# A fused retention and mixture-of-experts kernel: output projection in split halves, packed router, reordered first and eighth steps

## What was changed

- The output projection of pairs 1 to 6 becomes a split product: ScalarE copies `yT` into a high part (`y_top`), VectorE forms the low part (`y_rest`), and `w_o` gets high and low parts (`wo_s`) once. Pairs 0 and 7 stay plain float32.
- The router multiplies both parts of its weights in one matmul of 16 columns: 4 matmuls for a pair in place of 6; VectorE adds the two halves where it copied before.
- Head: the projections of pair 0 begin with the high parts; pair 1's gate projection comes in two halves, one in another bank; `v_project` of pair 2 moves into step 1; group norm of pair 0 goes ahead of the last mask product, the subtractions for the later weights go behind it; statistics of pair 0 are taken in halves at once; pair 2's projections use two tensors.
- Eighth and ninth step: `x1_lo` before `variance`, x1 transposes before the transposes of ret, squares later, y transposes and output later by one product, `expert_lo(2, 5)` earlier, `rows_lo(0)` ahead of the last shared sum.
- Slots: the expert's number is loaded into a register once for a slot, ahead of time, in place of twice.

Cut to its core:

```diff
+            if t == 2:
+                return duo[2 + s // 2][:, s % 2, :]
             return duo[3][:, s % 2, :]
+        def gate_bank(t, k):
+            return duo[2][:, 1, :] if t == 1 else duo[1][:, k, :]
...
+        def in_parts(a):
+            return 1 <= a < PAIRS - 1
...
+            def y_top(a):
+                for k in range(KT):
+                    act.wait_ge(sig.yT_ok, KT * a + k + 1)
+                    nc.scalar.activation(yT_hi[:, k, :], yT[:, k, :], ACT.Copy).then_inc(sig.yT_top, 1)
...
-                    squared(a)
+                    if t not in (2, PAIRS):
+                        squared(a)
                 if has(f):
                     x1_hi(f)
+                    if t in (2, PAIRS):
+                        squared(a)
                     if t == PAIRS:
                         expert_hi(0)
...
-                if has(t + 1):
+                if has(t + 1) and t != 1:
                     x_hi(t + 1)
                 if t == 1:
-                    for j in range(6):
+                    for j in range(2):
+                        off_diagonal(t, j)
+                    gate_act(t, [1])
+                    for j in range(2, 6):
                         off_diagonal(t, j)
                     ret_copy(t, 0)
+                    x_hi(t + 1)
...
+                    if in_parts(a):
+                        y_top(a)
...
+            def second_x_lo():
+                for k in range(KT):
+                    pool.wait_ge(sig.xT_hi, KT + k + 1)
+                    nc.gpsimd.tensor_tensor(xT_of(1)[:, 1, k, :], x_in[:, k, :], f32(xT_of(1)[:, 0, k, :]), ALU.subtract)\
+                        .then_inc(sig.xT_lo, 1)
             def group_rstd(a):
                 pool.wait_ge(sig.var_ok, 2 * a + 2)
                     norm_scales(f)
                 if has(t):
                     turn(t, 0)
+                    if t == 0:
+                        second_x_lo()
...
+            def y_rest(a):
+                for k in range(KT):
+                    dve.wait_ge(sig.yT_top, KT * (a - 1) + k + 1)
+                    nc.vector.tensor_tensor(yT_lo[:, k, :], yT[:, k, :], f32(yT_hi[:, k, :]), ALU.subtract)\
+                        .then_inc(sig.yT_rest, 1)
...
-                expert_lo(2, 5)
...
-                nc.vector.tensor_copy(logits[:, :, :], x1_duo(p)[:, 1, 0:TILES * EXPERTS].rearrange("p (q e) -> p q e", e=EXPERTS))\
+                parts = x1_duo(p)[:, 1, 0:2 * TILES * EXPERTS].rearrange("p (q h e) -> p q h e", h=2, e=EXPERTS)
+                nc.vector.tensor_reduce(logits[:, :, :], parts.rearrange("p q h e -> p q e h"), X, ALU.add)\
...
                 if t == 2:
                     products(t, 0)
-                    statistics(f)
                     products(t, 1)
-                    moments(f)
                 elif has(a):
                     masked(a, 0)
                     if has(f):
                     products(t, 3)
                     swap(t, 0)
                     swap(t, 1)
-                    v_biased(t)
+                    if t != 2:
+                        v_biased(t)
                 if t == 1:
                     variance(a)
-                    for n in range(4):
-                        masked(t, n)
-                    later_weights_lo()
+                    masked(t, 0)
+                    masked(t, 1)
+                    masked(t, 2)
+                    group_norm(a)
+                    masked(t, 3)
                 elif t == PAIRS:
+                    x1_lo(f)
                     variance(a)
-                    x1_lo(f)
                     expert_lo(0, 3)
                 elif has(a):
                     x1_lo(f)
                     shared_product(f, 0)
                     if t < PAIRS:
                         choose(f)
-                    shared_product(f, 1)
+                        shared_product(f, 1)
                     group_norm(a)
                     if t == PAIRS:
+                        shared_product(f, 1)
                         choose(f)
                         gated(a)
                     shared_product(f, 2)
                     shared_product(f, 3)
                     if t == PAIRS:
                         expert_lo(1, 4)
+                        expert_lo(2, 5)
                 if t == 1:
-                    group_norm(a)
+                    shared_weights_lo()
                 if has(a) and t < PAIRS:
                     gated(a)
+                if t == 1:
+                    v_biased(t + 1)
+                    later_weights_lo()
+                if in_parts(a):
+                    y_rest(a)
                 if has(f):
                     shared_sum(f, 0)
                     if t == PAIRS:
                         shared_sum(f, 1)
                     if t == PAIRS:
                         plan_early()
-                if has(a) and t < PAIRS:
+                if t == 1:
+                    output_sum(a, [0])
+                    statistics(a, [0, 1])
+                    output_sum(a, [1])
+                    statistics(a, [2, 3])
+                    moments(a)
+                elif has(a) and t < PAIRS:
                     output_sum(a)
...
+            rows_lo(0)
             shared_sum(PAIRS - 1, 1)
-            rows_lo(0)
...
+                if t == 0:
+                    pe.wait_ge(sig.xT_hi, KT)
+                    pe.wait_ge(sig.w_hi, g + 1)
+                    for n, (a, b) in enumerate(PASSES):
+                        if n == 1:
+                            pe.wait_ge(sig.xT_lo, KT)
+                        if n == 2:
+                            pe.wait_ge(sig.w_lo, g + 1)
+                        for k in range(KT):
+                            last = mm(q_k_bank(t, s), wqk[:, side, a, k, P * g:P * (g + 1)], xT_of(t)[:, b, k, :],
+                                      start=n + k == 0, stop=n == len(PASSES) - 1 and k == KT - 1)
+                    last.then_inc(sig.qk_ps, 1)
+                    return
                 pe.wait_ge(sig.xT_lo, KT * (t + 1))
-                if t == 0:
-                    pe.wait_ge(sig.w_lo, g + 1)
+                if t == 2:
+                    pe.wait_ge(sig.retT_ok, 2 * t)
+                    if s > 1:
+                        pe.wait_ge(sig.z_ok, s - 1)
...
-            def gate_project(t):
+            def gate_project(t, parts=range(KT)):
                 if t == 0:
                     pe.wait_ge(sig.w_lo, 3)
-                for n in range(KT):
-                    three(duo[1][:, n, :], lambda part, k: wvg[:, part, k, D + P * n:D + P * (n + 1)],
+                for n in parts:
+                    if t == 1:
+                        pe.wait_ge(sig.retT_ok, 2)
+                        pe.wait_ge(sig.gate_ok, KT + n)
+                    three(gate_bank(t, n), lambda part, k: wvg[:, part, k, D + P * n:D + P * (n + 1)],
...
-                three(x1_duo(f)[0:EXPERTS, 0, :], lambda part, k: wr[:, part, k, :],
-                      lambda part, k: x1T[:, part, k, :], KT).then_inc(sig.lgT_ps, 1)
+                for k in range(KT):
+                    for part in range(2):
+                        last = mm(x1_duo(f)[0:2 * EXPERTS, 0, :], wr[:, k, :, :].rearrange("p h e -> p (h e)"),
+                                  x1T[:, part, k, :], start=k + part == 0, stop=k + part == KT)
+                last.then_inc(sig.lgT_ps, 1)
...
+                if in_parts(a):
+                    pe.wait_ge(sig.yT_rest, KT * a)
+                    if a == 1:
+                        pe.wait_ge(sig.w_lo, 7)
                 for q in range(TILES):
-                    for k in range(KT):
-                        last = mm(duo[3][:, q // 2, D * (q % 2):D * (q % 2 + 1)], yT[:, k, q * P:(q + 1) * P],
-                                  wo[:, k, :], start=(k == 0), stop=(k == KT - 1))
+                    if in_parts(a):
+                        halves = (yT_hi, yT_lo)
+                        last = three(duo[3][:, q // 2, D * (q % 2):D * (q % 2 + 1)],
+                                     lambda part, k: halves[part][:, k, q * P:(q + 1) * P],
+                                     lambda part, k: wo_s[:, part, k, :], KT)
+                    else:
+                        for k in range(KT):
+                            last = mm(duo[3][:, q // 2, D * (q % 2):D * (q % 2 + 1)], yT[:, k, q * P:(q + 1) * P],
+                                      wo[:, k, :], start=(k == 0), stop=(k == KT - 1))
                     if q % 2:
                         last.then_inc(sig.o_ps, 1)
+            def expert_of(s):
+                pe.wait_ge(sig.plan_ok, 2 if s < EARLY else 4)
+                return pe.value_load(slot_ei[0:1, one(s)], min_val=0, max_val=EXPERTS - 1)
...
-                if has(t):
+                if has(t) and t != 2:
                     v_project(t)
+                if t in (2, PAIRS):
+                    x1_transposes(f)
                 if has(a):
                     ret_transposes(a)
-                if has(f) and t <= PAIRS:
```

(84 more changed lines are left out.)

26 lines of the change are left out of this document (10 added, 16 removed).

## The computation

```python
# x: 16 sequences x 256 tokens x 256
q, k, v, g = (x @ w + b for w, b in ((w_q, b_q), (w_k, b_k), (w_v, b_v), (w_g, b_g)))
q, k = theta_shift(q), theta_shift(k)                       # 8 heads of 32
ret = (q @ k.T / scale * decay_mask) @ v                    # per head
ret = group_norm(ret) * gn_weight + gn_bias                 # per head
x1 = layernorm(x + (silu(g) * ret) @ w_o + b_o)
logits = x1 @ router_w.T                                    # 8 experts, the best one is taken
routed = expert(x1 * sigmoid(best logit))                   # 256 -> 2*512 -> 256, SiLU gate
shared = (silu(x1 @ shared_gate_w) * (x1 @ shared_up_w)) @ shared_down_w
out = layernorm(x1 + shared + routed)
```

## Where the time went without the edit

| | before |
|---|---|
| time, median of 3 (range) | 630.55 us (630.29 to 630.74) |
| the profiled execution's own time | 629.26 us |
| its span | 627.3 us |
| TensorE matmul (PE) busy | 579.0 us, 92% of the span |
| VectorE (DVE) busy | 366.6 us, 58% |
| ScalarE (ACT) busy | 202.8 us, 32% |
| GpSimd (POOL) busy | 298.3 us, 48% |
| mean granted TensorE clock | 0.971 |

### Profiler output for the unedited kernel

One profiled execution on the slowest core, in us unless ns is written; L12 is line 12 of the kernel. 1 busy time (PEld: TensorE's weight loads), 2 busy tenths in 40 slices (PEclk: granted clock), 3 DMA queues, 4 the chain that ended last, 5 costly groups with the idle time before them and its releaser, 6 DMA issues. The chain is left out here.

```text
span 627.3 us, 10897 instructions
## 1 busy us (share of the span) xinstructions
PE 579.0 (92%) x3590; PEld 466.5 (74%) x3590; DVE 366.6 (58%) x789; ACT 202.8 (32%) x365; POOL 298.3 (48%) x310
## 2 busy tenths in 40 slices
PE   5896799999999999999999789889999999999991
PEld 4673578788788778778777477678888888888870
DVE  4785484776875864964855466726644444444441
ACT  3323042342342341341421744123333333333320
POOL 0325076176184193282383417515676555555532
PEclk9798799999999999999999899989999999999996
DMA  7900010320312202201281405542243222222200
GB/s 265 317 4 2 33 68 2 68 68 14 61 62 39 69 30 67 68 3 34 69 334 35 135 0 136 172 150 77 76 77 81 78 83 82 78 76 77 76 33 18
DMA packets 36997, 50.47 MB, mean 80 GB/s; under 512 B 10528, under 2 KB 29472, under 8 KB 36800
## 3 DMA queue, kind: packets, MB, share of 16 engines
q1 hardware_dynamic: 27696, 31.24, 16.3%
q0 software_dynamic: 6048, 15.39, 8.4%
q10 hardware_dynamic: 3200, 3.15, 1.5%
HBM read 36.21 MB, written 13.96 MB: 80 GB/s over the span
## 5 line engine op out<-in xcount | busy, mean ns | idle before, releaser
L1332 PE MATMUL duo<-w_gu_hi,xsT 128*128 x312 | 107.3, 405 | 2.7 <-issue 2.7
L1332 PE MATMUL duo<-x1T,wsgu 128*128 128x512 f32 x384 | 94.0, 397 | 1.2 <-DVE hT L962 1.2
L1332 PEld LDWEIGHTS duo<-x1T,wsgu 128*128 128x128 f32 x384 | 71.5, 189 | 17.3 <-DVE hT L962 1.7
L1282 DVE SCALAR_TENSOR_TENSOR eh<-duo,seat,e_act 128x512 f32<-128x512 f32 x39 | 29.3, 751 | 80.8 <-PE duo L1332 80.8
L1626 PE MATMUL duo<-w_dn,ehT 128*128 x312 | 73.8, 379 | 1.6 <-ACT ehT L713 1.6
L731 POOL TENSOR_TENSOR turned<-turned,swapped 128x1024 f32<-128x1024 f32 x16 | 38.4, 2420 | 73.8 <-DVE swapped L902 73.8
L1332 PEld LDWEIGHTS duo<-w_gu_hi,xsT 128*128 128x128 f32 x312 | 59.4, 190 | 14.7 <-issue 3.4
L842 POOL DMA_INDIRECT out_rows<-of,seat x39 | 39.8, 1019 | 55.3 <-DVE of L1301 53.2
L1626 PEld LDWEIGHTS duo<-w_dn,ehT 128*128 128x128 f32 x312 | 56.2, 190 | 8.0 <-issue 1.8
L1332 PE MATMUL duo<-w_gu,xsT 128*128 x156 | 61.6, 395 | 0.0
L543 ACT ACTIVATE sims<-duo 128x256 f32<-128x256 f32 x64 | 21.3, 382 | 113.0 <-PE duo L1368 113.0
(11 more groups left out here) (150 smaller groups left out, 990.6 us busy)
## 6 DMA issues: line engine op xcount, KB each, us to landing
w_gu<-L_ffn_gate_up_proj SPq DMA_DIRECT2D x8, 1024.0 KB, 8.7
x_in<-x_t SPq DMA_DIRECT2D x8, 512.0 KB, 6.0
x_res<-L_attn_x SPq DMA_DIRECT2D x8, 512.0 KB, 4.3
xz_d<-zs SPq DMA_DIRECT2D x8, 512.0 KB, 5.1
xz_d<-x SPq DMA_DIRECT2D x7, 512.0 KB, 5.0
w_dn<-L_ffn_down_proj SPq DMA_DIRECT2D x4, 512.0 KB, 5.9
w_dn<-L_ffn_down_proj ACTq DMA_DIRECT2D x4, 512.0 KB, 12.2
rot<-rotation SPq DMA_DIRECT2D x1, 1024.0 KB, 7.9
```

The lines of the kernel that those rows point to most:

```text
L1282: nc.vector.scalar_tensor_tensor(out=eh[:, :], in0=duo[s % 2][:, 1, :], scalar=f32(seat[:, s, :])[:, 2:3], in1=e_act[:, :], op0=ALU.mult, ...
L1332: last = mm(out_, left(a, k), right(b, k), start=start and k == 0 and n == 0, stop=stop and k == kt - 1 and n == len(PASSES) - 1)
```

## Expected

The prediction took the matrix engine (TensorE) to bound the kernel. It summed 6 us (steady part), 8 us (head) and 4.5 us (eighth step and hand-over) to 18.5 us saved, so 612 us, range 606.5 to 619.5.

## Measured

The kernel now needs 4.7% less time.

| | before | after |
|---|---|---|
| time, median | 630.42 us | 600.06 us (599.61 to 600.24, four runs) |
| ratio | | 0.9527, 95% interval 0.9501 to 0.9553: faster |
| the profiled execution's own time | 629.26 us | 600.01 us |
| its span | 627.3 us | 598.0 us |
| PE busy | 579.0 us | 564.2 us, 94% |

What follows compares the result with a forecast made beforehand.

Steps and rivals of the forecast that it cites:

- the steady part: Steps with hardly a TensorE gap: split output projections save 3.4 us, shorter routers 4 us; 6 of 7.4 us counted.
- The new chain over ScalarE and VectorE: Strongest way to end slower: split of yT adds about 2.5 us in six pairs, time about 637 us; slower's chance 0.04.
- the eighth step with the hand-over: Late part up to the slots: earlier or later operations address gaps of 2.32, 1.98 and 2.31 us; 4.5 us counted.
- The slots, which were to stay as they are: Last part of the kernel: no saving counted, as the slots' register loads hide behind matmuls.
- the term of the head: First 85 us: closing gaps of 3.83 and 2.40 us, about 1.6 us from the clock, smaller waits; 8 us counted.

## Review

### Why the prediction was wrong

The main cause of the gain is the new order of the first three steps: with all of it undone, the router of pair 0 starts 16.98 us later (87.55 for 70.57 us) and the time goes from 600.06 to 613.9 us. By the traces of before and after, the head (all before the router of pair 0) gave 17.3 of the 29.3 us saved.

Right: that TensorE bounds the kernel, and that the head, the eighth step and the hand-over to the slots have gaps to close.

Right in size: the steady part. The prediction said that the split output projection and the packed router save 6 us, as fewer or shorter matmuls help where TensorE has no gaps. The stretch of steps 2 to 7 shrank from 251.30 to 245.10 us; with both edits undone it took 251.30 us again, and the last router came 6.33 us later. A projection saved 0.39 us and a router 0.47 us from start to next start, where 0.56 and 0.5 us had been read. The new chain over ScalarE and VectorE (the high and low parts of the gated result) lay under the shared down projection, as was argued: no gap stood ahead of the split output projection. The Trainium skill, "FP8 and Floating Point Precision", section "TensorE Precision Notes", says that a true FP32 product takes 4 passes through the array. No run here counts the passes; with the plain projection put back, its eight products of 256 columns took 3.54 us, 0.44 us each, which as an estimate with the page's four passes is 0.11 us a pass. Three passes for four would make 0.33 us, but the split product measured 3.15/8 = 0.39 us, 0.13 for each float32r matmul; the measurement decides, and the gain is a tenth, not a quarter.

Right in sum, partly by luck: the eighth step with the hand-over, forecast at 4.5 us for three gaps of 2.32, 1.98 and 2.31 us. The eighth step alone gave 4.52 us, though it has only the first two: its gaps shrank by 2.3 us in all, and its work by 2.2, of which the packed router is about 0.4 and most of the rest the clock (0.96 before, 1.00 after). The hand-over, from the last router to slot 0, gave nothing (24.10 us before, 24.95 after): the register load and the row subtraction were moved ahead and the gap of 2.31 us is gone, but the rows of slot 0 came late and TensorE waited 3.77 us for them. The slots, which were to stay as they are, gave 2.09 us; most of it, 1.84 us, lies ahead of slot 0's down projection (9.59 us from the first matmul of slot 0 before, 7.75 after), where the first matmuls had run at the low clock (slot 0's gate and up product took 4.43 us before and 3.27 after, to the start of the next work). No run undid the edits of the eighth step, of the hand-over or of the slots, so these shares are read from the two traces and not shown by an experiment.

Wrong: the term of the head, "with smaller waits I count 8 us". It measured 17.3 us. The step that failed is that only the two largest gaps of the head were priced, 3.83 us ahead of the y transposes and 2.40 us ahead of the output projection, and the low clock only on that one projection, 1.6 us. Two things were missing.

- The first 52 us, up to the y transposes. The new order of VectorE's first work, the low part of pair 1's x on GpSimd and the gate in halves were in the diff but got no term. With these undone alone the router of pair 0 came 8.37 us later. Each of the gaps there is small (1.85, 0.74, 1.03 and 1.28 us before, in the rows below), but together they make 4.9 us beside the 6.2 that were priced, and the clock was low behind some of them. With two still smaller ones they come to 6.2 us, of which 2.3 are left after the change.
- The clock. Over the head, TensorE's work itself took 6.1 us less (66.42 us busy before, 60.28 after), four times the 1.6 us counted. With the group norm put back alone, the work behind the gap of 3.99 us took 2.9 us more than at the full clock; with the value projection put back alone, the output projection took 5.38 us for 3.69 behind a gap of 3.03 us.

The kernel before, TensorE:

```profile
23.58 1.63 PE L1368 MATMUL duo<-turned 32*128 32x256 f32 x16 [1.85 <-issue]
25.95 2.93 PE L1332 MATMUL duo<-x1T,wqk 128*128 128x512 f32 x6 [0.74 <-DVE x1T L880]
...
47.89 0.94 PE L1368 MATMUL duo<-turned 32*128 32x256 f32 x16 [1.03 <-ACT gateT L576]
50.10 1.83 PE L1368 MATMUL duo<-turned 32*128 32x256 f32 x16 [1.28 <-DVE sims L911]
```

The two edits that were priced, the earlier group norm and the moved value projection, delayed the router by 5.79 and 3.60 us when each was undone alone, 9.4 together, for 7.8 counted; the unpriced ones by 8.4. Single traces of the head differ by about 1.5 us, so the 1.6 us between 9.4 and 7.8 says little, and the 8.4 us say much: omission made most of the miss, not a wrong duration.

Undoing an edit did not always cost as much time as it delayed the routers, and the reason lies in the hand-over. In the profiled executions the last router came 16.96 us later with the head undone, 8.38 with the first 52 us undone, and 6.33 with the projection and router edits undone. But the hand-over behind it was 3.4, 3.2 and 5.1 us shorter than in the changed kernel, and the spans grew by only 13.2, 4.8 and 3.3 us. With the group norm or the value projection put back alone, the hand-over hid nothing: the last router came 5.79 and 3.56 us later and the spans grew by 6.3 and 5.5 us. That their medians rose by only 4.0 and 3.3 us is the scatter between executions, as both profiled ones were the slowest of four.

The length of the hand-over goes with the time that GpSimd takes to issue the gather of slot 0's rows. It was 2.7 to 3.0 us in five of the eight traces, and the hand-over then took 24.1 to 26.1 us (the kernels before and after, group norm put back, value projection put back, down weights loaded late). It was 1.0 us in the other three, and the hand-over took 19.8 to 21.8 us (the head, the projection and router edits, or the first 52 us undone). That the one causes the other is not shown: in the kernel before the gather took 2.80 us, and yet its rows were there in time (no gap at TensorE's transposes of them), and with the down weights loaded late the gap at these transposes was 1.66 us behind a gather of 3.00 us. What makes this gather slow in one kernel and not in another is open: with ScalarE's loads held back it was slow as well. What those loads did delay, by some 2 us, is the landing of the rows after the issue.

### What to carry to other kernels

In a stretch where TensorE has many short gaps, add them all up and see which of the edits touches each, before pricing any one: busy time against the length of the stretch gives the sum in one reading (66.4 of 87.9 us here, with 7.8 us of it before the first matmul). Price a closed gap as the gap plus what the work behind it can lose at the low clock, as read from the same work elsewhere (1.97 us for 1.09, 5.32 for 3.69). It need not lose it in every execution: with the group norm put back, four executions ran from 599.27 to 606.38 us. And time a removal by the start of a later piece of work too, not by the end alone: a wait for a DMA further on can hide half of what was saved or lost (the last router 6.33 us later, the span 3.3 us longer, with the projection and router edits undone).

### What the runs showed of the hardware that was not expected

The low clock at the start is not the same from run to run, in kernels whose first 24 matmuls are the same: these took 8.60, 8.46, 7.94, 7.17 and 7.11 us in five kernels that share the new start, and 8.36, 8.58 and 7.35 us with the old one. The trace of before had matmuls at half rate at 26 us (2.93 us for six) behind gaps of 1.85 and 0.74 us; with the head undone the gaps were 1.75 and 1.43 us and the same six took 1.65 us, and the clock fell later, at 48 us. So a gap of one or two microseconds may or may not cost the clock, and single traces of the head differ by some 1.5 us (router of pair 0 at 70.57 us in the changed kernel, at 72.07 us in the one whose only difference lies 300 us later, where the same six matmuls took 2.77 us behind a gap of 2.01 us and one of 0.17). The full clock over the changed kernel's head is thus what its one trace shows, and not something that each execution keeps. The Trainium skill, "TensorE: Matmul & The Clock Gate", section "Part 1: The HAM clock gate (the "warmup" mystery)", says that the gate has two states, half and full rate, and that how many matmuls a kernel starts with at the low one varies between runs. These traces agree: 1.65 and 2.93 us are near the two rates, and the first 24 matmuls varied by 1.5 us (7.11 to 8.60).
